# Wide attention's probabilities times values: from fp32 head by head to three fp32r passes over four heads

### Which function is being tuned?

```python
q = (x @ wq + bq).reshape(b, t, G, QPG, D).transpose(0, 2, 3, 1, 4) + pe   # G, QPG, D = 4, 4, 128
kv = (x @ wkv + bkv).reshape(b, t, G, 1, 2 * D).transpose(0, 2, 3, 1, 4)
k, v = kv[..., :D] + pe, kv[..., D:]
scores = einsum('bgqtd,bgksd->bgqts', q, k) / sqrt(D)      # causal mask
probs = softmax(scores)
out = einsum('bgqts,bgksd->btgqd', probs, v).reshape(b, t, G * QPG * D)
return out @ wo
```

### What does the change do?

The values vw (fp32) and the transposed probabilities are each split into an fp32r high part and an fp32r low part (the rest). ScalarE makes the high parts by a copy to fp32r, GpSimd the low part of the values, VectorE the low part of the probabilities; VectorE's plain copy of pT goes. The product is three passes, high x high, low values x high, high values x low, each over all four heads of a "first" unit at once (512 columns), or over both heads of a "second" unit for each of its two key tiles (256 columns). The ring of probT goes from 3 units to 2. prob, probT and the high part of the values have buffers of their own that share memory with those of the narrow attention (an, pexp); the low part of the values lies in kr[:, 1].

```diff
@@ -49,7 +49,7 @@
 
 UN = 12
 UW = 12
-N_P, N_PT = 4, 3
+N_P, N_PT = 4, 2
 N_E = 4
 T_LAG = 13
 SH = T_LAG + 2
@@ -122,9 +122,15 @@
         kr = sb("kr", [P, 2, C, 2, S], F32R)
         stk = sb("stk", [P, 2, 2, 8, S], F32R)
         vn = sb("vn", [P, 2, 2, NH, 32])
-        an = sb("an", [P, 2, C, S])
-        pbuf = sb("pbuf", [P, 2 * N_E, 512])
-        prob, probT, pexp = pbuf[:, 0:N_P, :], pbuf[:, N_P:N_P + N_PT, :], pbuf[:, :, :].rearrange("p (n e) k -> p n e k", e=2)
+        with ExitStack() as narrow:
+            def sb_narrow(name, shape, dt=F32):
+                return narrow.enter_context(nc.sbuf_tensor(name, shape, dt))
+
+            an = sb_narrow("an", [P, 2, C, S])
+            pexp = sb_narrow("pexp", [P, N_E, 2, 512])
+        v_high_part = sb("v_high_part", [P, TILES, DW], F32R)
+        prob = sb("prob", [P, N_P, 512])
+        probT = sb("probT", [P, N_PT, 2, 512], F32R)
         nmx = sb("nmx", [P, 2, 2, 4, 2])
         mT = sb("mT", [NH, 2, P], F32R)
         ones = sb("ones", [NH, P], F32R)
@@ -216,6 +222,8 @@
         wk_parts = kr[:, 0, :, :, 0:P].rearrange("p c a n -> p a c n")
         wd_raw = (kw[:, :].rearrange("p (w d) -> p w d", d=D), vw[:, :, :].rearrange("p t (h d) -> p (t h d)", h=1)
                   .rearrange("p (w d) -> p w d", d=D))
+        v_parts = (v_high_part[:, :, :],
+                   kr[:, 1, :, :, :].rearrange("p c a s -> p (c a s)").rearrange("p (t d) -> p t d", d=DW))
         raw = qw[:, :, :].rearrange("p (u c) n -> p u c n", u=2)
 
 
...
@@ -586,11 +597,17 @@
                     pe.wait_ge(oread.sem, oread.free(o0 + o, 2))
                 pe.wait_ge(copied.sem, copied.done(u0 + u))
                 bank = pO[o % 2]
-                for q in range(4):
-                    h, kt = (h0 + q, 0) if kind == "first" else (h0 + q // 2, q % 2)
-                    src = probT[:, u % N_PT, q * P:(q + 1) * P]
-                    a = pe.matmul(bank[:, h * P:(h + 1) * P], vw[:, 2 * b + kt, :], src, start=kt == 0,
-                                  stop=kind == "first" or kt == 1, skip_group_check=True)
+                if kind == "first":
+                    for m, (pv, pp) in enumerate(PASSES):
+                        a = pe.matmul(bank[:, :], v_parts[pv][:, 2 * b, :], probT[:, u % N_PT, pp, :],
+                                      start=m == 0, stop=m == 2, skip_group_check=True)
+                else:
+                    dst = bank[:, h0 * P:(h0 + 2) * P].rearrange("p (h k) -> p h k", h=2)
+                    for m, (pv, pp) in enumerate(PASSES * 2):
+                        kt = m // 3
+                        src = probT[:, u % N_PT, pp, :].rearrange("p (h t k) -> p h t k", h=2, t=2)[:, :, kt, :]
+                        a = pe.matmul(dst, v_parts[pv][:, 2 * b + kt, :], src, start=m == 0, stop=m == 5,
+                                      skip_group_check=True)
                 a.then_inc(pved.sem, 1)
 
             def keep_busy(times):
@@ -846,8 +863,8 @@
                     transpose_unit(u0, u)
                 u = wide_unit(phase, k - 4)
                 if u is not None:
-                    if u == UW // 2:
-                        wide_read(pe, phase, g, "second", QPG + 1)
+                    if u % (UW // 2) == 0:
+                        pe.wait_ge(v_low, g * 2 + (1 if u == 0 else 2))
                     wide_value(u0, 2 * (u // 3) + (u % 3 > 0), o0, u, u % 3 < 2, u // 3, *wide_units[u])
 
                 def take_wide(what, m):
@@ -1155,6 +1172,12 @@
                 pool.wait_ge(sem_, k + 1)
                 pool.tensor_tensor(low, x, high, ALU.subtract).then_inc(sem_, 1)
 
+            def values_low(g, half):
+
+                pool.wait_ge(v_high, g * 2 + (half + 1))
+                t = slice(4 * half, 4 * half + 4)
+                pool.tensor_tensor(v_parts[1][:, t, :], vw[:, t, :], v_parts[0][:, t, :], ALU.subtract).then_inc(v_low, 1)
+
             def low_activations(sub, b, xt):
                 bs = slice(b * S, (b + 1) * S)
                 low_piece((XT[:, :, bs], xt[:, :, :, bs]), b, xt_hi[sub], xt_lo[sub])
@@ -1205,6 +1228,8 @@
                             pool.tensor_tensor(frs[:, :], fve[:, :], mhalf[:, 0:2], ALU.pow).then_inc(f_rstd, 1)
                         if o == 48:
                             ln_root(2, b)
+                if sub == 0 and stop > 3 and s == WIDE_AT + QPG + 4:
+                    values_low(0, 0)
                 if sub == 0 and stop > 3 and 54 <= s < 59:
                     low_piece(W_PIECES[s - 54], s - 54, w_hi, w_lo)
                 if sub == 4 and stop > 5 and s in (16, 22, 28, 34):
@@ -1220,6 +1245,9 @@
                         wide_step("first", 0, s - WIDE_FROM)
 
             def wide_step(phase, g, k):
+                for what, half, at in (("second", 1, 7), ("first", 0, 19)):
+                    if k == SECOND_AT[phase] + at and not (what == "first" and phase == "last"):
+                        values_low(g + (1 if what == "first" else 0), half)
                 u = wide_unit(phase, k - 1)
                 if u is not None:
                     norm(g * UW, u, wide_units[u][1])
...
@@ -1445,6 +1476,11 @@
                             act.wait_ge(q_out[w], 32 * (B // 2))
                             act.wait_ge(k_out[w], 32 * (B // 2))
                     high_piece(W_PIECES[s - 53], w_hi)
+                if sub == 0 and stop > 3 and s == WIDE_AT + QPG + 3:
+                    for b in (B - 2, B - 1):
+                        full(act, "out", 0, b)
+                    result(act, "wide", QPG + 1)
+                    values_high(0)
                 if sub == 0 and stop > 3 and s == 60:
                     act.wait_ge(ld["w"], 16)
                     bias_tables(0)
@@ -1477,8 +1513,25 @@
                 x, dst = piece
                 act.activation(dst[:, 0], x, ACT.Copy).then_inc(done, 1)
 
+            def values_high(half):
+
+                act.activation(v_parts[0][:, 4 * half:4 * half + 4, :], vw[:, 4 * half:4 * half + 4, :],
+                               ACT.Copy).then_inc(v_high, 1)
+
+            def turned_high(u0, u):
+                act.wait_ge(transp.sem, transp.done(u0 + u))
+                act.wait_ge(pved.sem, pved.free(u0 + u, N_PT))
+                act.activation(probT[:, u % N_PT, 0, :], pT, ACT.Copy).then_inc(p_high.sem, 1)
+
             def wide_step(phase, g, k):
                 u0 = g * UW
+                for what, half, at in (("second", 1, 6), ("first", 0, 18)):
+                    if k == SECOND_AT[phase] + at and not (what == "first" and phase == "last"):
+                        wide_read(act, phase, g, what, QPG + 1)
+                        values_high(half)
+                u = wide_unit(phase, k - 3)
+                if u is not None:
+                    turned_high(u0, u)
                 if 1 <= k < 5:
                     if k == 1:
                         act.wait_ge(ld["wo"], g * 16 + 16)
@@ -1606,9 +1659,9 @@
                 dve.reciprocal(rinv[:, u % N_P, 0:n], rsum[:, u % N_P, 0:n]).then_inc(recip.sem, 1)
 
             def copy_unit(u0, u):
-                dve.wait_ge(transp.sem, transp.done(u0 + u))
+                dve.wait_ge(p_high.sem, p_high.done(u0 + u))
                 dve.wait_ge(pved.sem, pved.free(u0 + u, N_PT))
-                dve.tensor_copy(probT[:, u % N_PT, :], pT).then_inc(copied.sem, 1)
+                dve.tensor_tensor(probT[:, u % N_PT, 1, :], pT, probT[:, u % N_PT, 0, :], ALU.subtract).then_inc(copied.sem, 1)
 
             def ln_stats(sub, b):
 
```

More of the change, by code:

```diff
@@ L251, in build @@
         transp = Steps(sem("transpose_done"))
+        p_high = Steps(sem("probT_high"))
         copied = Steps(sem("probT_done"))
+        v_high = sem("wide_values_high")
+        v_low = sem("wide_values_low")
         pved = Steps(sem("pv_done"))
@@ L1269, in _ @@
             act.sem_inc(exped.sem, AHEAD)
+            act.sem_inc(p_high.sem, AHEAD)
             act.sem_inc(n_exp.sem, AHEAD)
@@ L1327, in queries_or_keys @@
                     act.wait_ge(w_used, G)
+                    if b == 1:
+                        act.wait_ge(pved.sem, pved.done(G * UW - 1))
                 if slot_uses(sub, b) > 0:
```

### What did one profiled run look like?

How to read it: one execution, slowest core, us unless ns; L and a number is a source line. 1 busy time by engine, 2 the same in 40 slices (tenths; PEclk the granted TensorE clock), 3 DMA queues, 4 the chain that set the end, 5 groups by cost and what they waited for, 6 DMA issues and landing times. The chain is left out here.

```text
span 793.5 us, 13029 instructions
## 1 busy us (share of the span) xinstructions
PE 685.2 (86%) x4561; PEld 534.5 (67%) x4561; DVE 445.9 (56%) x971; ACT 280.5 (35%) x639; POOL 191.0 (24%) x226
## 2 busy tenths in 40 slices
PE   6578997787789899998998998688998799999993
PEld 5346554454456788887887887445555588888882
DVE  1243566748765654563564465253552367777777
ACT  3014634934414451460370342112344422222220
POOL 4011001302101531450350332112110223343421
PEclk9579998879999999999999999896998989999998
DMA  5996710010000101110020001873530001111101
GB/s 191 208 307 157 179 26 2 1 34 1 1 1 1 28 11 35 30 42 1 8 68 0 1 2 40 200 159 81 121 81 2 1 9 52 40 59 40 40 20 53
DMA packets 36893, 46.25 MB, mean 58 GB/s; under 512 B 4336, under 2 KB 28784, under 8 KB 36848
## 3 DMA queue, kind: packets, MB, share of 16 engines
q1 hardware_dynamic: 36336, 45.52, 21.9%
q10 hardware_dynamic: 512, 0.13, 0.1%
HBM read 31.81 MB, written 13.63 MB: 57 GB/s over the span
## 5 line engine op out<-in xcount | busy, mean ns | idle before, releaser
L1563 DVE TENSOR_REDUCE nmx<-pS 128x4 f32<-128x1024 f32 (+1 forms) x48 | 58.7, 1224 | 107.6 <-PE pS L520 107.5
L1294 ACT ACTIVATE pbuf<-pTO 128x1024 f32<-128x1024 f32 x48 | 49.1, 1024 | 108.2 <-PE pTO L540 108.1
L1137 POOL TENSOR_TENSOR pbuf<-pbuf,rinv 128x512 f32<-128x512 f32 x48 | 50.0, 1042 | 150.2 <-DVE rinv L1606 150.2
L1284 ACT ACTIVATE pbuf<-pS,nmax 128x128 f32<-128x128 f32 (+1 forms) x128 | 52.4, 418 | 91.8 <-DVE nmax L1600 91.7
L1143 POOL TENSOR_TENSOR rstd<-veps,mhalf 128x2 f32<-128x2 f32 x24 | 16.8, 699 | 210.4 <-DVE veps L1628 210.4
L1401 ACT ACTIVATE sg<-pS 128x512 f32<-128x512 f32 x34 | 20.3, 597 | 104.6 <-PE pTO L748 52.5
L936 PEld LDWEIGHTS pG<-wr,hid 128*128 128x128 f32 x408 | 53.3, 191 | 5.0 <-issue 2.5
L936 PE MATMUL pG<-wr,hid 128*128 128x256 f32 x408 | 54.4, 283 | 2.2 <-DVE X L1976 2.2
L1976 DVE SCALAR_TENSOR_TENSOR X<-pG,cwe,X 128x256 f32<-128x256 f32 x136 | 56.2, 475 | 0.0
L889 PE MATMUL pG<-stk,qr 128*128 128x512 f32 x192 | 51.6, 407 | 4.4 <-DVE prT L1779 2.2
L748 PE MATMUL pS<-XTr,wr 128*128 128x512 f32 x204 | 54.5, 403 | 0.0
(11 more groups left out here) (202 smaller groups left out, 1454.7 us busy)
## 6 DMA issues: line engine op xcount, KB each, us to landing
stk<-qk_stacks SPq DMA_DIRECT2D x64, 192.0 KB, 4.7
wqkv<-in_wexp SPq DMA_DIRECT2D x17, 384.0 KB, 3.0
qk_stacks<-kr SPq DMA_DIRECT2D x8, 512.0 KB, 4.8
qk_stacks<-qr SPq DMA_DIRECT2D x8, 512.0 KB, 3.8
ww<-in_wwide SPq DMA_DIRECT2D x8, 512.0 KB, 3.6
qk_stacks<-kr SPq DMA_DIRECT2D x8, 256.0 KB, 3.9
qk_stacks<-qr SPq DMA_DIRECT2D x8, 256.0 KB, 2.7
X<-in_x SPq DMA_DIRECT2D x4, 256.0 KB, 2.9
```

The lines of the kernel that those rows point to most:

```text
L1137: pool.tensor_tensor(v, v, rinv[:, u % N_P, 0:n].unsqueeze(2).broadcast_to(list(v.shape)), ALU.mult).then_inc(normed.sem, 1)
L1284: e = act.activation(dst[:, h, :], src[:, h, :], ACT.Exp, bias=nmax[:, u % N_P, h:h + 1], accum_out=rsum[:, u % N_P, h:h + 1])
L1294: act.activation(pexp[:, n % N_E, :, :], pTT[:, :, :], ACT.Exp).then_inc(n_exp.sem, 1)
L1563: dve.reduce_max(dst, pSS[:, :, :].rearrange("p e (h k) -> p e h k", h=4 if kind == "first" else 2), AX.X, negate=True).then_inc(n_max.sem, 1)
```

### What were the times without the change?

| | us |
|---|---|
| median of 3 runs | 795.32 (794.38 to 806.41) |
| profiled execution | 795.52 |
| its span on the core | 793.5 |
| TensorE matmul busy | 685.2 (86%) |
| TensorE weight load busy | 534.5 (67%) |
| VectorE busy | 445.9 (56%) |
| ScalarE busy | 280.5 (35%) |
| GpSimd busy | 191.0 (24%) |

### What was expected?

TensorE was taken to set the pace between 260 and 490 us. From 795.3 us, 7.8 us of lighter products came off and 4 us of longer chain went back: 791.5 us, range 784 to 800.

### What happened to the run time?

The edit cost 1.4% of the run time.

The changed kernel took 805.85 us (median of 4, 802.92 to 810.06), the kernel before beside it 794.85 us: a ratio of 1.0138, 95% interval 1.0082 to 1.0194, so about 11 us slower. The profiled execution took 806.45 us, with a span of 804.4 us at a mean granted clock of 0.918 (before: 793.5 us at 0.933).

What follows compares the result with a forecast made beforehand.

Steps and rivals of the forecast that it cites:

- That TensorE bounds the stage: Between 260 and 490 us TensorE sets the pace, its matmuls busy for 39.9 us of a 40 us stretch.
- The saving of 7.8 us: Values products in fp32r passes instead of eight fp32 records: 16 x 0.19 + 32 x 0.15 = 7.8 us off TensorE.
- The estimate of 0.235 us for one matmul of 512 columns: Time of one fp32r pass of a "first" unit, taken from twelve such matmuls in 2.98 us.
- the 0.70 us forecast: Three fp32r passes over 512 columns for a "first" unit's values product, in place of 0.89 us.
- The chain's price of 4 us: ScalarE's copy and VectorE's waiting subtraction delay TensorE in steps without projections: 8 x 0.5 = 4 us back.
- ScalarE has room on average: ScalarE, busy 12.4 of 40 us, can take 28 us of rounding copies, though its order is fixed.
- The strongest rival of the prediction: Longer chain stalls TensorE 0.6 us in a third or more of 48 units and at seams: 14 us, 801.5; no separate chance.
- The splits of the values, put at nothing: Splitting the values, counted as eight operations off TensorE, fits in idle time and adds nothing to the sum.
- The clock, which the forecast took as given: TensorE's granted clock: the forecast has no term or size for a change in it.

### Why was the prediction wrong?

The forecast was 791.5 us (784 to 800); measured were 805.85 us. The main cause: splitting the transposed probabilities put a 0.6 us copy on ScalarE and a subtraction behind it into every one of 48 units. With the new product but without that copy and low part the kernel took 796.16 us, so this chain costs some 10 to 12 us (805.85 - 796.16 = 9.7 by the medians, 806.2 - 794.0 = 12.2 by the means). By the profiled executions it made the stage, from the start of the first unit's maximum to that of the last one's, 9.4 us longer (217.1 to 226.5 us). The second cause is the clock that TensorE was granted behind the stage. It was lower than before with the chain and without it, and so the kernel without the chain, whose stage was 5.5 us shorter than before, was not faster than before.

Set against the kernel before, the 10.9 us between the profiled spans are 3.9 us in the stage and 8.1 us behind it, less 1.1 us ahead of it. Of the 14 us by which the forecast missed, some 5 are the chain's price and some 8 the clock.

- **That TensorE bounds the stage.** True on average (39.9 of 40 us busy in one stretch) but not at every unit. Where the next product waits for the finished bank to be copied to aw and subtracted, time saved on a product became a wait: at one such place the next weight load came 0.55 us late before and 0.71 us late with the product changed alone.
- **The saving of 7.8 us.** About right: TensorE's busy time in the stage fell by 7.2 us with the product changed alone (210.4 to 203.2), of which 1.7 us came back as waits, so the stage became 5.5 us shorter (222.6 to 217.1 us). The estimate of 0.235 us for one matmul of 512 columns is the distance of two starts, not the shown 2.98 us over twelve, which is 0.248. Of a "first" unit's passes the second started 0.32 us behind the first, and the others followed at 0.23 and 0.24 us, so that with the next weight load they took 0.81 us in place of the 0.70 us forecast.
- **The chain's price of 4 us.** This is the step that failed first, a term that was mis-sized. The mechanism was named and the place was right (copy ahead of the exponentials, ahead of aw), but the size was less than half: TensorE's idle time in the stage rose by 9.2 us (12.3 to 21.5), 7.5 of them from the chain (13.9 to 21.5 from the product alone to the whole change). A copy of equal size on ScalarE that nobody waited for gave 4.6 of these 7.5; the waiting for its result and the low part gave the other 2.9. "ScalarE has room on average" (12.4 of 40 us busy) was the error: at the place shown it was busy without a break for three microseconds, with exponentials, pieces of the next weights and the copy to aw in a row. The strongest rival of the prediction, stalls of 0.6 us in a third of the units and at the seams, priced at 14 us and ending at 801.5 us, was nearer than the forecast.
- **The splits of the values, put at nothing.** That held nearly. They are sixteen operations and not eight (eight copies on ScalarE, eight subtractions on GpSimd); with four of them instead of sixteen TensorE idled 0.7 us less in the stage (20.8 against 21.5).
- **The clock, which the forecast took as given.** This term was missing, and it is the larger part of the miss. The stage ended only 2.8 us late (479.0 against 476.2 us); the other 8.1 us arose behind it, where the change alters only the last few units. There 317.3 us at a clock of 0.93 became 325.4 us at 0.90, and time times clock is 295 and 293 us, so the 8 us are clock. Averaged over the executions, span times granted clock grew by 2.5 us (739.8 against 737.3) and the rest of the span, what the lower clock took, by 8.5 us (64.1 against 55.6). It is not the chain's alone: the kernel with the product changed alone took 327.4 us behind the stage, also at 0.90. And the size is uncertain, for the changed kernel has four executions (0.918 to 0.925), and 6 of 25 of the kernel before in a later series were as slow, 803.6 to 808.8 us at 0.915 to 0.919.

The Trainium skill's page "TensorE: Matmul & The Clock Gate", Part 1, says that a hardware block sets TensorE's clock to 1.2 or 2.4 GHz by how busy TensorE has lately been. The traces agree on the two levels: stretches stand at 0.50 or at 1.00, and means between come from windows that hold both. They agree on a fall in idle time too, but an equal wait can pass without one. Here are the changed kernel's wait ahead of a late product, with the window that begins in it (half clock from 488.7 us on), and the same wait in the kernel before, with its window:

```profile
489.42 0.58 PE L609 MATMUL pTO<-probT,v_high_part 128*128 128x256 f32 x1 [2.21 <-DVE stk L1934]
488.70:495.40 6.70, 5.98 (x21) 4.93 (x22) 2.51 (x6) 1.08 (x2) 1.74 (x2) 0.50 0.00 0
```
```profile
486.33 1.16 PE L592 MATMUL pTO<-pbuf,vw 128*128 128x128 f32 x8 [2.08 <-DVE stk L1881]
486.30:492.00 5.70, 5.67 (x42) 5.16 (x43) 1.82 (x4) 1.08 (x2) 1.45 (x2) 1.00 0.00 0
```

Nor was less idle time enough. With 27 needless matmuls put into the wait for the first narrow scores (and 15 ahead of it), the clock of 480 to 600 us was 0.93 instead of 0.83 in the changed kernel, and 0.84 instead of 0.91 in the kernel before, in one profiled execution of each. Over the executions in the means the clock rose from 0.920 to 0.929 in the changed kernel and did not rise in the kernel before (0.932 and 0.929). Which pattern of work at this seam draws the low clock stays open.

VectorE's subtraction follows ScalarE's copy because it reads the copy. The Trainium skill's page "PSUM — Partial Sum Buffer", in "PSUM bank collisions raise a hardware error", adds that two engines may not access one bank in the same partitions at once, so that reads of pT by ScalarE and VectorE would need an order even if the data did not ask for one. No run here shows it; reading pT from both at once was not tried.

### What carries over to other kernels?

A bottleneck engine's saving counts only at units where it is fed in time; look at the smallest slack of the loop, not at the average load of the engine that gets the new work. An in-order engine charges its new work to everything behind it in its own program: here a copy whose result nobody needed, with the wait ahead of it, gave some 60% of the idle time that the whole chain gave (4.6 of 7.5 us). And before a forecast of one per cent, see how much of the span already runs at the lower clock (here some 56 us of 793 were lost to it before the change) and allow for that share to move by several us either way.

### What did the runs show of the hardware?

The clock moved more than the work did. Executions of the kernel before ran from 791.52 to 808.77 us in one series, with granted clocks from 0.936 to 0.915. A needless filler of TensorE, 42 matmuls in all, left the changed kernel's time as it was (805.54 us) while the time lost to the clock went from 64.1 to 57.1 us, and it made the kernel before slower by 1%, where that time went from 53.9 to 57.1 us. Behind the stage, where the kernels before and after the change do nearly the same work, 317.3 us at a granted clock of 0.93 became 325.4 us at 0.90. A rounding copy by VectorE from PSUM to fp32r cost no more than its plain copy: the first took 0.67 us (128 x 512) in the kernel with the product changed alone, the second 0.67 us in the kernel before.
